# Second attention of a fused two-layer block: position products stored by token, summed on TensorE, with two PSUM banks and one buffer per tile

## What was changed

- The matmul that projects the keys (L818) and the copy of its result to KT (L813) move from the block of the hidden scale to that of the down projection; there the copy stands ahead of ScalarE's four casts (`high_parts`, L836), and half of the value matmuls (L1097) stand behind.
- The block of the row statistics (`finish_stats`) is merged into the attention's block.
- Brel is written by token: eight 256 KB transfers in runs of 256 bytes, one as each bank is copied; it is read back in eight 256 KB transfers in runs of 2 KB.
- TensorE adds Brel to the scores by a float32 identity matmul; VectorE's add is gone. Each tile has its own two banks for scores and transposes and its own `soft`, which exp overwrites.
- The sums of values and of positions write the two halves of the columns in turn; the sums of values of tiles 1 to 3 stand behind those of the positions. The copy of the last tile's transposes is shared by ScalarE and VectorE.
- 8 matmuls of 512 columns open the block; 4 instead of 40 (of 256 columns) keep TensorE busy during the wait for Brel.

```diff
@@ hidden_scale / l0_ffn_down @@
-            act.wait_ge(m.lw.k_done, 1)
-            act.activation(m.KT[:, :], m.ps[6], ACT.Identity, bias=m.proj_bias[:, 1:2])
...
-            pe.matmul(m.ps[6], m.proj_t[:, 1, :], m.CT[:, 0:512], start=True, stop=True).then_inc(m.lw.k_done, 1)
...
+            act.wait_ge(m.lw.k_done, 1)
+            act.activation(m.KT[:, :], m.ps[6], ACT.Identity, bias=m.proj_bias[:, 1:2])
             high_parts(act, m, range(4))
...
+            values(0)
             for u in range(HALVES):
                 pe.wait_ge(sm.quantized, u + 1)
...
+            pe.matmul(m.ps[6], m.proj_t[:, 1, :], m.CT[:, 0:512], start=True, stop=True).then_inc(m.lw.k_done, 1)
+            values(1)
@@ l1_attention @@
-    scores = m.six[:, 0:2048].rearrange("p (r j x) -> p r j x", r=4, j=2)
-    turned = m.wide[2][:, :]
-    pos_sums = m.ps7[:, :]
+    scores = [m.banks[:, 1024 * j:1024 * (j + 1)] for j in range(GROUP)]
+    turned = scores
+    value_bank = (m.ps[0], m.ps[2], m.ps[4], m.ps[6])
+    pos_sums = (m.ps[1], m.ps[3])
...
-                sp.dma_start(m.rel_dram[half].rearrange("y b t s -> (y b) (t s)"), m.rel[half][:, :]).then_inc(rl.saved[half], 16)
...
-                        sp.dma_start(heads, m.rel_dram[half, 8 * x:8 * (x + 1), 2 * j:2 * j + 2].rearrange("n c t s -> (c t) n s")).then_inc(m.rel_sem[j], 16)
+            for n in range(8):
+                sp.wait_ge(rl.out[n % 4], n // 4 + 1)
+                sp.dma_start(m.rel_dram[8 * n:8 * (n + 1)].rearrange("t y s -> y t s"), rel_tile(n).rearrange("y (t s) -> y t s", s=S)).then_inc(rl.saved, 16)
+            sp.wait_ge(rl.saved, 8 * 16)
+            for j in range(GROUP):
+                sp.wait_ge(sm.w1_low, j + 1)
                 for c in range(2):
+                    rows = m.rel_dram.rearrange("t (x b n) s -> t b x (n s)", x=2, n=8)[:, 2 * j + c]
+                    sp.dma_start(m.rel_in[j][c * S:(c + 1) * S].rearrange("p (x n) s -> p x (n s)", x=2), rows).then_inc(m.rel_sem[j], 16)
...
+                for p in range(2):
+                    saved = m.pv_dram[:, 32 * part + p:32 * (part + 1):2]
+                    sp.dma_start(saved, m.pv[p * S:(p + 1) * S, 256 * part:256 * (part + 1)].rearrange("n (t e) -> n t e", e=2 * DH1)).then_inc(sm.pv_saved, 16)
...
-            add(0)
-            add(1)
-            shift(0)
-            shift(1)
-            add(2)
-            add(3)
-            shift(2)
-            shift(3)
+            for j in range(GROUP):
+                shift(j)
+            dve.wait_ge(sm.p_turned, GROUP)
+            dve.tensor_copy(m.p_t[:, GROUP - 1, 512:1024], turned[GROUP - 1][:, 512:1024]).then_inc(sm.pt_half, 1)
...
-                        reach(pe, pj.spread_out[r], u)
-                        ins = pe.matmul(spread_bank[r], m.choose[group(r), u, part, :], ...)
+                        ins = pe.matmul(spread_bank[4 * u + r], m.choose[group(r), u, part, :], ...)
...
+            def add(j):
+                pe.wait_ge(m.rel_sem[j], 32)
+                placed = m.rel_in[j][:, :, :].rearrange("p (x n) s -> p n x s", x=2)
+                for half in range(2):
+                    ins = pe.matmul(scores[j][:, 512 * half:512 * (half + 1)].rearrange("p (n x s) -> p n x s", n=4, x=2), m.ident[:, :],
+                                    placed[:, 4 * half:4 * (half + 1)], start=False, stop=True)
+                ins.then_inc(sm.added, 1)
...
+                    for c in range(2):
+                        ins = pe.matmul(value_bank[j][S * c:S * (c + 1), 2 * W * pair:2 * W * (pair + 1)], m.p_t[:, j, P * pair + S * c:P * pair + S * (c + 1)],
+                                        m.v_block[:, j, c, pair, :, :].rearrange("p q w -> p (q w)"), start=True, stop=True)
...
-                for t in range(32 * half, 32 * (half + 1)):
-                    ins = pe.matmul(pos_sums[half * S:(half + 1) * S, 16 * (t % 32):16 * (t % 32 + 1)], p[:, :, t], m.pos_v[:, t, :],
+                for k in range(16 * part, 16 * (part + 1)):
+                    for odd in range(2):
+                        ins = pe.matmul(pos_sums[part][odd * S:(odd + 1) * S, cols(k % 16, 2 * DH1)], p[:, :, 2 * k + odd], m.pos_v[:, 2 * k + odd, :],
...
+            stay_warm(EARLY)     # at the start of the block; EARLY, WARM = 8, 4
...
             scores_of(0)
+            for r in range(4):
+                pe.wait_ge(rl.out[r], 2)
             stay_warm(WARM)
-            pe.wait_ge(sm.added, 2)
             scores_of(1)
+            add(0)
+            add(1)
+            add(2)
+            turn(0)
+            add(3)
+            turn(1)
+            turn(2)
+            turn(3)
             pe.wait_ge(m.pos_loaded, 32)
-            turn(0)
-            turn(1)
             sum_values(0)
-            turn(2)
-            sum_values(1)
-            turn(3)
-            sum_values(2)
-            for half in range(2):
-                sum_pos(half)
-            sum_values(3)
+            for part in range(2):
+                sum_pos(part)
+            for j in range(1, GROUP):
+                sum_values(j)
```

More of the change, by code:

```diff
@@ L1092, in _, with values @@
         def _(pe):
-            for r in range(OWN // 2):
+            def values(r):
                 for b in range(4):
@@ L1118, in l1_attention, with rel_tile, heads @@
 def l1_attention(nc, m):
-    pj, rl, sm = m.pj, m.rl, m.a1
+    pj, rl, sm, st = m.pj, m.rl, m.a1, m.stat_sems[0]
     W = DH1 + 1
     PAIRS, HT = 2, GROUP // 2
-    WARM = 40
+    EARLY, WARM = 8, 4
     bias_q = m.proj_bias[:, 0:1]
-    spread_bank = [m.ps[4 + r] for r in range(4)]
-    scores = m.six[:, 0:2048].rearrange("p (r j x) -> p r j x", r=4, j=2)
-    turned = m.wide[2][:, :]
-    pos_sums = m.ps7[:, :]
-    att_bank = (m.ps[0], m.ps[1])
+    spread_bank = [m.ps[k] for k in (4, 5, 6, 7, 2, 3, 0, 1)]
+    rel_bank = spread_bank[0:4]
+    scores = [m.banks[:, 1024 * j:1024 * (j + 1)] for j in range(GROUP)]
+    turned = scores
+    value_bank = (m.ps[0], m.ps[2], m.ps[4], m.ps[6])
+    pos_sums = (m.ps[1], m.ps[3])
+    att_bank = (m.ps[5], m.ps[7])
+    own = slice(0, OWN)
+    rstd, var = m.row_rstd[:, own], m.row_tmp[:, own]
     def group(r):
         return slice(32 * r, 32 * (r + 1))
-    def token(t):
-        return t % 2, t // 2
+    def rel_tile(n):
+        return m.rel[n // 4][:, 512 * (n % 4):512 * (n % 4 + 1)]
+    def heads(j):
+        return scores[j].rearrange("p (h s) -> p h s", s=S)
     with nc.Block() as block:
@@ L1168, in _ @@
         def _(dve):
+            step = Chain(dve, st.dve)
+            row_variance(dve, step, m, own)
+            dve.sem_inc(st.variance, 1)
+            dve.wait_ge(st.root, 1)
+            refine_root(dve, step, var, rstd, m.row_tmp2[:, own])
             for j in range(GROUP):
@@ L1177, in _ @@
             ins.then_inc(pj.keys, 1)
+            for r in range(OWN // 2):
+                for p in range(2):
+                    half = slice(p * S, (p + 1) * S)
+                    src = m.ps[2 + r][half, :].rearrange("s (x n p d) -> s x n p d", x=4, p=2, d=DH1)[:, :, :, p, :]
+                    bias = m.bv_rows[half, :].rearrange("s (n p d) -> s n p d", p=2, d=DH1)[:, :, p, :].unsqueeze(1).to_broadcast([S, 4, NH1 // 2, DH1])
+                    out = m.v_block[half, 2 * r:2 * r + 2, :, :, p, 0:DH1].rearrange("s i c n d -> s (i c) n d")
+                    dve.tensor_tensor(out, src, bias, ALU.add).then_inc(sm.v_out, 1)
             dve.wait_ge(pj.q_out, 1)
@@ L1192, in _ @@
                 dve.wait_ge(rl.done, n + 1)
[L1193 to L1210, removed]
+                dve.tensor_copy(rel_tile(n), rel_bank[n % 4]).then_inc(rl.out[n % 4], 1)
@@ L1274, in _ @@
         def _(act):
+            act.wait_ge(st.variance, 1)
+            act.activation(rstd, var, ACT.Ln).then_inc(st.log, 1)
+            act.wait_ge(st.log, 1)
+            act.activation(rstd, rstd, ACT.Exp, scale=-0.5).then_inc(st.root, 1)
             act.wait_ge(pj.turned, 1)
@@ L1297, in exp, with p_out, pos_out @@
                 act.wait_ge(sm.shifted, j + 1)
-                reach(act, sm.p_turned, j - 1)
-                act.activation(m.expd[j % 2][:, :, :], m.soft[j % 2][:, :, :], ACT.Exp, scale=DH1 ** -0.5).then_inc(sm.exped, 1)
-            def p_out(j):
+                act.activation(m.soft[j][:, :, :], m.soft[j][:, :, :], ACT.Exp, scale=DH1 ** -0.5).then_inc(sm.exped, 1)
+            def p_out(j, n=1024):
                 act.wait_ge(sm.p_turned, j + 1)
-                act.copy(m.p_t[:, j, :], turned).then_inc(sm.pt_out, 1)
+                act.copy(m.p_t[:, j, 0:n], turned[j][:, 0:n]).then_inc(sm.pt_out, 1)
             def sums_out(j):
                 act.wait_ge(sm.av_done, j + 1)
[L1307 to L1316, removed]
+                act.copy(m.av[:, j, :], value_bank[j][:, 0:NH1 * W]).then_inc(sm.av_out, 1)
+            def pos_out(part):
+                act.wait_ge(sm.pv_done, part + 1)
+                act.copy(m.pv[:, cols(part, 256)], pos_sums[part][:, 0:256]).then_inc(sm.pv_out, 1)
```

(80 more changed lines are left out.)

67 lines of the change are left out of this document (24 added, 43 removed).

## The computation

```python
x = x + tanh(g_ffn[0]) * _L0_ffn_ref(_layernorm(x), ...)
x = x + tanh(g_xattn[1]) * _L1_xattn_ref(_layernorm(x), ctx, ctx, pos_k, pos_v, mask, Wq, bq, Wk, bk, Wv, bv, Wo, bo)
x = x + tanh(g_ffn[1]) * _L1_ffn_ref(_layernorm(x), ...)

def _L1_xattn_ref(query, key, value, pos_k, pos_v, mask, ...):
    q, k, v = proj(query, Wq, bq), proj(key, Wk, bk), proj(value, Wv, bv)
    A = einsum('bhtd,bhsd->bhts', q, k)
    Brel = einsum('bhtd,tsd->bhts', q, pos_k)        # one small matrix for each token t
    scores = (A + Brel) / sqrt(DK)
    scores = where(mask == 0, neg, scores)
    attn = where(mask == 0, 0.0, softmax(scores))
    x = einsum('bhts,bhsd->bhtd', attn, v)
    x = x + einsum('bhts,tsd->bhtd', attn, pos_v)    # again one for each token
    return x.transpose(0, 2, 1, 3).reshape(b, -1, F) @ Wo.T + bo
```

## The kernel as it stood

| | us |
|---|---|
| median of 3 runs | 374.13 |
| lowest, highest | 373.97, 377.12 |
| the profiled execution, its own time | 371.73 |
| its span, slowest core (8 cores: 362.1 to 369.7) | 369.7 |
| PE, PEld, DVE, ACT, POOL busy, of the span | 256.1, 205.2, 238.0, 180.1, 113.4 |

### One profiled run, no edit

One profiled execution on the slowest core, in us unless ns is written; L12 is line 12 of the kernel. 1 busy time (PEld: TensorE's weight loads), 2 busy tenths in 40 slices (PEclk: granted clock), 3 DMA queues, 4 the chain that ended last, 5 costly groups with the idle time before them and its releaser, 6 DMA issues. The chain is left out here.

```text
span 369.7 us, 4720 instructions; the slowest of 8 cores (362.1 to 369.7 us)
## 1 busy us (share of the span) xinstructions
PE 256.1 (69%) x1466; PEld 205.2 (55%) x1466; DVE 238.0 (64%) x553; ACT 180.1 (49%) x397; POOL 113.4 (31%) x153
## 2 busy tenths in 40 slices
PE   0699944997997860154753637765889935999984
PEld 0698933886886750131310514542779824788863
DVE  4799778769787879839697655409700054587770
ACT  1167920675787794258662613603331102975630
POOL 8880034006474435166331008650000000011221
PEclk9999999999998995579886655597555555899996
DMA  4999813000000000004796430672000210230000
GB/s 111 274 185 125 231 56 88 3 0 0 2 3 0 1 0 0 3 1 66 194 282 49 57 44 2 233 172 51 0 2 1 45 13 1 86 146 0 0 1 28
DMA packets 49156, 23.61 MB, mean 64 GB/s; under 512 B 37188, under 2 KB 45228, under 8 KB 48572
## 3 DMA queue, kind: packets, MB, share of 16 engines
q1 hardware_dynamic: 48844, 23.32, 28.3%
q10 hardware_dynamic: 288, 0.00, 0.0%
HBM read 20.09 MB, written 3.23 MB: 63 GB/s over the span
## 5 line engine op out<-in xcount | busy, mean ns | idle before, releaser
L1536 POOL TENSOR_TENSOR KT<-KT,stage_xt 128x512 f32<-128x512 f32 x7 | 9.0, 1288 | 106.7 <-DVE stage_xt L1569 106.7
L611 PEld LDWEIGHTS bank<-values,c_t 128*128 128x128 f32 x256 | 34.3, 197 | 12.3 <-DVE c_t L421 8.2
L611 PE MATMUL bank<-values,c_t 128*128 128x68 f32 x256 | 33.8, 275 | 5.6 <-DVE c_t L421 5.5
L595 PE MATMUL banks<-q_masked,k_pad 128*128 128x256 f32 x128 | 37.5, 421 | 0.0
L421 DVE TENSOR_TENSOR c_t<-banks,decay 128x512 f32<-128x512 f32 x32 | 21.9, 690 | 10.8 <-PE bank L611 7.5
L595 PEld LDWEIGHTS banks<-q_masked,k_pad 128*128 128x128 f32 x128 | 24.2, 208 | 2.7 <-issue 0.3
L688 ACT ACTIVATE decay<-banks 128x512 f32<-128x512 f32 x32 | 19.0, 597 | 12.0 <-PE banks L602 11.7
L256 POOL TENSOR_TENSOR values<-C,value_mean 64x1024 f32<-64x1024 f32 x8 | 15.5, 1938 | 28.5 <-DVE value_mean L326 27.9
L698 ACT ACTIVATE hsq<-bank 64x128 f32<-64x128 f32 x64 | 17.4, 271 | 11.4 <-PE bank L611 10.8
L566 PE MATMUL banks<-gate_w,C 128*128 128x16 f32 x64 | 14.4, 372 | 12.2 <-DMA C<-in_ctx_t_dram 12.2
L566 PEld LDWEIGHTS banks<-gate_w,C 128*128 128x128 f32 x64 | 14.3, 332 | 12.2 <-issue 12.1
(11 more groups left out here) (347 smaller groups left out, 710.8 us busy)
## 6 DMA issues: line engine op xcount, KB each, us to landing
X<-in_x_dram SPq DMA_DIRECT2D x4, 512.0 KB, 9.4
C<-in_ctx_t_dram SPq DMA_DIRECT2D x4, 512.0 KB, 10.3
k_pad<-in_ctx_t_dram SPq DMA_DIRECT2D x4, 512.0 KB, 11.3
C<-in_ctx_v_dram SPq DMA_DIRECT2D x4, 512.0 KB, 8.5
W_raw<-in_W_dram SPq DMA_DIRECT2D x1, 2048.0 KB, 12.2
rel_dram<-C SPq DMA_DIRECT2D x2, 1024.0 KB, 4.3
W_raw<-rel_dram SPq DMA_DIRECT2D x16, 128.0 KB, 3.5
C<-weight_dram SPq DMA_DIRECT2D x2, 1024.0 KB, 5.9
```

What stands on the lines that cost most here:

```text
L595: ins = pe.matmul(banks[n % SCORE_BANKS].rearrange("p (k c s) -> p k c s", k=MASKS, c=2)[:, :, c, :], m.k_pad[:, 2 * n + c].rearrange("p r ...
L611: ins = pe.matmul(banks[6 + n % 2][:, 4 * W * k:4 * W * (k + 1)], m.c_t[n % 2][:, P * k:P * (k + 1)], tile[:, k], start=True, stop=True)
```

## On the chip

New time over old: 0.957, so faster.

The kernel takes 358.1 us (median; 355.6 to 361.0) instead of 374.05 (371.6 to 377.1): ratio 0.957, 95% interval 0.952 to 0.961. One of its four runs (361.0) was in the slower state that a die of the chip sometimes shows; the ratio uses fast runs alone. The profiled execution took 356.56 us, its span is 354.4 us on the slowest core (8 cores: 344.7 to 354.4). The two profiles begin to differ at the hidden scale, and absolute times drift by some us between cores before that point, so stretches are compared between fixed points of the same core, from the start of one instruction to the start of another.

The account below looks back on a forecast made before the run. Where the change acts, the kernel was taken as a chain: Brel's return from DRAM, then tiles through one shared pair of banks. Terms -9.5, -1, +4, +2.5, -2 and about -2 made -8 us: 366 us, range 358 to 372.

Parts of the forecast that it names:

- The column halves: In the position sums: weight loads hold them and alternating halves does not shorten these; they stay 13.8 us for 64 tokens.
- The tail behind the position sums: Behind the position sums: three value sums (10.4 us) replace one, 3 us lost, plus 1 for writes in small pieces.
- The softmax chain: From Brel's first tile to the position sums: VectorE's maximum and subtraction alone pace tiles; 19 instead of 28.6, 9.5 us less.
- Brel's arrival: Brel's return through DRAM: its 256-byte pieces become writes that start with the first bank; 0 to 2 us earlier.
- The way by which the kernel was to end slower: Brel's small writes at half the reads' speed: adds start 10 us later, kernel takes 376 us; chance of slower 0.05.
- The way in: Ahead of Brel: hidden scale loses key matmul, 1.4 us; casts 2.5 us later net; query spread and merged block return 2.
- The clock: Denser work has the clock granted longer: about 2 us less.

## Review

### Why the gain was foreseen and its size was not

The change made the kernel 16.0 us faster (374.05 to 358.1); 8 were predicted, 366 us in a range of 358 to 372, at whose very end 358.1 lies. The direction and the place were right, the size was half. The main cause: between the first tile's maximum and the first position sum the second attention takes 13.6 instead of 26.0 us, 12.4 us less, on the median core, because the tiles no longer wait for one another's sums and VectorE no longer adds Brel. Put back one at a time in the changed kernel, VectorE's add costs 5.4 us of it and the old order of the stages 4.9. Beside it the position sums, with alternating column halves, take 9.1 instead of 13.6 us, and the first maximum comes 3.5 us sooner behind the last Brel matmul.

- **The column halves: the step that failed.** The prediction held that the sums of positions "are held by weight loads, which alternating halves does not shorten". That weight loads held them fits: in the kernel before, 128 passes with 64 weight columns and 16 columns moved took 13.6 us, 106 ns each, at half clock, and another order of the same loads and moved columns changes that time. That the halves do not help was wrong, and the sum put them at nothing where the position sums alone became 4.5 us shorter. Given alone to the kernel before, alternation halved the position sums (7.0 us) at the same half clock, the value sums, also cut into smaller matmuls, took 1.90 instead of 3.47 us a tile, and the way from the hidden scale to the first update of X became 6.6 us shorter. Taken from the changed kernel by exchanging two loops, it cost 3.6 on that way: the position sums took 12.8 instead of 9.1 us, the value sums 2.6 instead of 1.8 a tile. The kernel before had float32 matmuls that already alternate (the value matmuls ahead of the down projection, 3.31 us of weight loads for 32 passes with 128x64 weights, 103 ns each) and seemed to say that halves do not help; but they move 128 columns a pass against 16 here, so they say nothing of what bounds the load. The Trainium skill, in "TensorEngine Tiling (Array Packing)", Key Properties, says that different tiles of the array can run weight loads and matmuls in parallel. With a column half as the tile these runs agree: 55 against 106 ns a pass.
- **The tail behind the position sums.** Predicted: 3 us lost to three value sums of 3.5 us, and 1 to small writes, 4 in all. Measured: 1.5 lost (7.1 to 8.6). The three sums took 5.33 us in all, not 10.4, and ended inside the position sums' trip through DRAM. The same missed step.
- **The softmax chain.** Predicted 19 us from Brel's first tile to the position sums instead of 28.6. The parts were right: 2.0 for the first add (1.98), 10.4 for VectorE's four tiles (10.5), 3 for the last exp, transpose and copy (2.9). The value sum of tile 0, put at 3.47 behind the copy, ran beside it (262.35, with the copy from 262.45), took 1.11 us at full clock and alternating, and held the position sums up by about 0.2 (copies down at 263.14, first sum at 263.30): 15.6 us. The term was mis-sized by 3.4.
- **Brel's arrival.** Predicted 0 to 2 us sooner; from the last Brel matmul to the first add it took 10.3 instead of 13.2 us, 2.9 sooner, and 13.0 with the old transfers put back. The other 0.6 of the 3.5 to the first maximum is that one add of TensorE's (2.0 us) stands ahead of it and not two of VectorE's. That the writes start with the first bank was seen, but they were sized at the speed of the 256-byte reads. The eight writes, issued from 232.43, were all down at 242.6, some 5 us after the last Brel matmul. The way by which the kernel was to end slower, writes at half the speed of reads, is refuted: the writes ran at 288 GB/s, the old reads of equal pieces at 139 to 213.
- **The way in.** Predicted: the hidden scale 1.4 us shorter, the casts 2.5 later net, 2 given back by spread and merged block, so 0.5 lost. Measured: 1.6 shorter, then 2.2 longer to the first Brel matmul, 0.6 lost. The net is right; its parts were not run one by one, and the 1.4 does not stand in the row that was given for it, which has the 2.05 us of the key matmul. VectorE's wait of 4.93 us ended 0.3 us behind the last cast.
- **The clock.** Predicted about 2 us. In the softmax it was 1.00 instead of 0.79, 0.60 and 0.50. With VectorE's add put back it fell to 0.50, and what the three extra adds do not explain is 1.7 us. With the old order put back it fell to 0.50 for the last two tiles, whose exps then start 5.1 us apart, where 3.5 lay between two at the full clock. The clock alone does not make the gain: even at 1.00 the old order takes 3.5 us a tile against 2.6, and with alternating halves alone the position sums of the kernel before gained at half clock. No run parts its share from the rest. In the position sums it was at about half in both kernels. In router and experts each core has one of two times, 67.6 or 70.2 us before (six cores and two), 67.3 or 69.9 changed (four and four), and the median's loss of 0.9 us is that count. Between 14 and 18 us behind the first update of X the changed kernel's four longer cores had a clock of 0.66 to 0.75, the others 0.80 to 0.88; why more cores are among the longer ones no run shows.

Summed: -1.6, +2.2, -3.5, -12.4, -4.5, +1.5, +0.9 make -17.4 on median cores, against 16.0 measured for the slowest core's time. Medians of parts do not add up exactly: the way from the hidden scale to the first update of X shrank by 16.0 (96.2 to 80.2), where its parts make 16.7. Single prices overlap: order, add, halves and transfers put back one by one cost 4.0, 5.4, 3.6 and 5.3 us on that way, 18.3 together. The moved key matmul, the matmuls that only keep TensorE busy, the merged block and the shared last copy were not run alone.

### What to carry to other kernels

Where each small matmul loads new weights of 64 columns and moves few (16 or 18 here), let consecutive ones write the two halves of the output partitions in turn; it is an exchange of two loops, and it halved the position sums in one kernel here and cut them by 29% in the other. Before sizing a pipeline by its engines' busy times, look for the queue that makes the next tile's first step wait for the last tile's last one: here ScalarE's exp stood behind the copy of an earlier tile's sums. When data must be turned through DRAM, put the small pieces on the side that can start early and be hidden behind the work that makes them.

### What the runs showed of the hardware

- Small pieces were faster as writes than as reads. Rates by slice, first the kernel before (2.25 us each from 195 us: two 8 KB-run writes at 397, then 256-byte reads), then the changed one (0.85 us each from 228 us: 256-byte writes, then 2 KB reads):

```profile
GB/s 25 26 121 0 0 99 74 74 76 91 1 0 0 0 0 0 7 397 222 324 183 157 139 191 213 46 0 0 0 0 0 0 0 0 7 0 0 0 0 0
```

```profile
GB/s 0 0 0 0 0 19 176 114 13 253 288 288 288 289 288 289 183 19 41 222 267 210 231 236 224 231 219 227 224 133 2 0 0 0 0 0 0 0 0 0
```

  Writes in runs of 256 bytes went at 288 GB/s, reads of 256 bytes at 139 to 213, and reads of 2 KB at only 210 to 267. The Trainium skill, in "DMA: Bandwidth & Descriptors", Specifications, asks for 512 bytes or more for full rate. The trace agrees in so far as 8 KB runs went at 397, but reads of 2 KB stayed below writes of 256 bytes, so here the size of a run does not settle the rate.

- Alternation gave 55 ns a pass where tokens k and 32 + k followed each other, and 71 where 2k and 2k + 1 did, with the same shapes and clock. A weight load reads one column in 64 of the transposed tiles in both; whether it is the neighbouring tokens that make it slower was not tried.
